# A transformer block with linear attention and a routed feed-forward: the attention loop written out, and two engines' orders within a tile rearranged

### What is the reference?

```python
h = layernorm(x) * (1 + ca) + sa
q, k, v = split(h @ qkv_w + qkv_b)                 # 16 heads of 8
q1 = relu(einsum('bhld,hdm->bhlm', q, proj)); k1 = relu(einsum('bhld,hdm->bhlm', k, proj))
context = einsum('bhlm,bhlmd->bhld', q1, cumsum(k1 x v, axis=2))
norm = einsum('bhlm,bhlm->bhl', q1, cumsum(k1, axis=2))
x = x + ga * ((context / (norm + 1e-6)) @ out_w + out_b)
h = layernorm(x) * (1 + cb) + sb
e = argmax(h @ gate_w.T + gate_b + expert_bias)     # one expert a token
x = x + gb * (relu(h @ w1[e] + b1[e]) @ w2[e] + b2[e])
```

### Which lines change?

`steps` writes every step out and no longer opens a loop. The `settled` calls in the attention steps, an increment of a semaphore that nobody waits for, are dropped. On VectorE, the reciprocal and the normalisation of x1 go ahead of the first mask; the five later gate operations go from steps 2 and 6 to steps 3 and 7, behind the masks; the value add goes ahead of the first norm's normalisation. On TensorE, the first half of the natural keys goes ahead of the transpose of the normalised output. The core of the diff (a line of three dots stands for what is left out):

```diff
-        def steps(engine, body, first, last, lo=1):
-            hi = GROUPS - 1
-            for n in range(first, lo * UNROLL):
-                body(n, n // UNROLL, n % UNROLL, lambda k, n=n: 0 <= n + k < TILES)
-            with engine.Fori(lo, hi) as i:
-                for u in range(UNROLL):
-                    body(i * UNROLL + u, i, u, lambda k: True)
-            for n in range(hi * UNROLL, last + 1):
+        def steps(body, first, last):
+            for n in range(first, last + 1):
                 body(n, n // UNROLL, n % UNROLL, lambda k, n=n: 0 <= n + k < TILES)
...
-                    settled(act)
...
# VectorE
-                if exists(0):
-                    mask(0)
                 if exists(-2):
                     dve.wait_ge(s["std2_done"], n - 1)
                     v.reciprocal(std2[:, 1:2], std2[:, 0:1]).then_inc(s["ln2_steps"], 1)
                     dve.wait_ge(s["ln2_steps"], 5 * (n - 2) + 4)
                     wait(dve, s["h_steps"], 2 * (n - 3) + 1)
-                    settled(dve)
                     v.tensor_scalar(xn2[:, :], stage[(u - 2) % UNROLL][:, COL_X:COL_X + E], mv2[:, 0:1], std2[:, 1:2],
                                     ALU.subtract, ALU.mult).then_inc(s["ln2_steps"], 1)
                 if exists(0):
+                    mask(0)
                     mask(1)
...
-                if u in (2, 6) and exists(-6):
+                if u in (3, 7) and exists(-7):
                     team = 2 * gr - 1 + u // TEAM
                     r = 6 * team
...
                     dve.wait_ge(s["gate_steps"], r + 1)
                     v.reduce_max(top[:, :], logits[:, :, :], AX.X).then_inc(s["gate_steps"], 1)
...
+                if u in (2, 6) and exists(-6):
...
+                    v.tensor_tensor(logits[:, :, :], ...).then_inc(s["gate_steps"], 1)
+                if exists(3):
+                    t, k = n + 3, (u + 3) % 4
+                    dve.wait_ge(s["qkv_ready"], t + 1)
+                    wait(dve, s["o_ready"], n)
+                    v.tensor_tensor(vaug[k]..., m1_ps[:, 2 * P:3 * P]..., vb_row..., ALU.add).then_inc(s["v_done"], 1)
                 if exists(4):
                     t, k = n + 4, (u + 4) % UNROLL
                     dve.wait_ge(s["std1_done"], t + 1)
                     v.reciprocal(std1[:, 1:2], std1[:, 0:1]).then_inc(s["ln1_steps"], 1)
...
-                if exists(3):
...
-                    v.tensor_tensor(vaug[k]..., m1_ps[:, 2 * P:3 * P]..., vb_row..., ALU.add).then_inc(s["v_done"], 1)
# TensorE
+                if exists(1):
+                    pe.wait_ge(s["feat_done"], 2 * (n + 1) + 1)
+                    natural_keys(0)
                 if exists(-1):
                     pe.wait_ge(s["norm_steps"], 3 * (n - 1) + 3)
                     if gates:
                         pe.wait_ge(s["gate_steps"], 6 * (2 * gr - 1 + u // TEAM) + 1)
                     tp(m2_ps[:, 0:P], o_n[:, :, :].rearrange("p h d -> p (h d)")).then_inc(s["onT_ready"], 1)
-                if exists(1):
-                    pe.wait_ge(s["feat_done"], 2 * (n + 1) + 1)
-                    natural_keys(0)
```

More of the change, by code:

```diff
@@ L315, in step @@
                     sp.wait_ge(s["ln1_steps"], 4 * (n - 2) + 4)
-                    settled(sp)
                     sp.wait_ge(s["xg_done"], n - 1)
-                    settled(sp)
                     sp.dma_start(x_in[k][:, :], x_t[bass.ds((n + 6) * P, P), :]).then_inc(x_loaded[k], 16)
@@ L325, in step @@
                         sp.wait_ge(s["split_steps"], 4 * t + done)
-                        if k == 0:
-                            settled(sp)
                         sp.dma_start(parts_dram[par, :, k, :, :],
                                      parts[par][:, k, :, :].rearrange("p q t -> p (q t)")).then_inc(s["parts_out"], 16)
-                    settled(sp)
                     sp.wait_ge(s["parts_out"], 48 * t + 48)
-                    settled(sp)
                     wait(sp, s["nat_ready"], 2 * n + 2)
@@ L347, in step @@
                     load_experts(range(n * EXPERTS // UNROLL, (n + 1) * EXPERTS // UNROLL))
-            steps(sp, step, FIRST, LAST)
+            steps(step, FIRST, LAST)
             sp.wait_ge(s["table_steps"], PAD_I_KNOWN)
@@ L422, in step @@
                     wait(pool, s["parts_out"], 48 * n + 48)
-                    settled(pool)
                     g.tensor_copy(parts[par][:, 0, :, :], qkT[:, par, :, :]).then_inc(s["split_steps"], 1)
@@ L479, in step @@
                     pool.wait_ge(s["h_steps"], 2 * t + 2)
-                    settled(pool)
                     pool.wait_ge(s["payload_done"], 2 * t + 2)
                     pool.wait_ge(s["ln2_steps"], 5 * t + 1)
-                    settled(pool)
                     g.indirect_dma_start(out=dispatch[:, :], out_offset=bass.IndirectOffsetOnAxis(ap=slot_i[:, u:u + 1], axis=0),
                                          in_=stage[u][:, :], in_offset=None).then_inc(scattered[u], 16)
-            steps(pool, step, FIRST, LAST)
+            steps(step, FIRST, LAST)
             pool.wait_ge(s["table_steps"], PADS_KNOWN)
@@ L601, in _ @@
             act.wait_ge(s["dve_setup"], SETUP_EPS)
-            steps(act, step, FIRST, LAST)
+            steps(step, FIRST, LAST)
             act.wait_ge(s["table_steps"], PAD_I_KNOWN)
@@ L708, in step @@
                 if exists(0):
+                    mask(0)
                     mask(1)
+                if u in (3, 7) and exists(-7):
+                    team = 2 * gr - 1 + u // TEAM
+                    r = 6 * team
+                    dve.wait_ge(s["gate_steps"], r + 1)
+                    v.reduce_max(top[:, :], logits[:, :, :], AX.X).then_inc(s["gate_steps"], 1)
+                    dve.wait_ge(s["gate_steps"], r + 2)
+                    v.tensor_tensor(same[:, :, :], logits[:, :, :], top[:, :, None].to_broadcast([P, TEAM, EXPERTS]),
+                                    ALU.is_equal).then_inc(s["gate_steps"], 1)
+                    dve.wait_ge(s["gate_steps"], r + 3)
+                    v.tensor_tensor(score[:, :, :], same[:, :, :], expert_rank[:, None, :].to_broadcast([P, TEAM, EXPERTS]),
+                                    ALU.mult).then_inc(s["gate_steps"], 1)
+                    dve.wait_ge(s["gate_steps"], r + 4)
+                    v.reduce_max(best[:, :], score[:, :, :], AX.X).then_inc(s["gate_steps"], 1)
+                    dve.wait_ge(s["gate_steps"], r + 5)
+                    wait(dve, s["rank_steps"], 5 * team - 2)
+                    v.tensor_tensor(onehot[:, :, :], expert_rank[:, None, :].to_broadcast([P, TEAM, EXPERTS]),
+                                    best[:, :, None].to_broadcast([P, TEAM, EXPERTS]), ALU.is_equal).then_inc(s["gate_steps"], 1)
                 if exists(4):
@@ L739, in step @@
                                     gbias[:, None, :].to_broadcast([P, TEAM, EXPERTS]), ALU.add).then_inc(s["gate_steps"], 1)
[L740 to L753, removed]
+                if exists(3):
+                    t, k = n + 3, (u + 3) % 4
+                    dve.wait_ge(s["qkv_ready"], t + 1)
+                    wait(dve, s["o_ready"], n)
+                    v.tensor_tensor(vaug[k][:, 0:HEADS * VH].rearrange("p (h d) -> p h d", h=HEADS)[:, :, 0:HD],
+                                    m1_ps[:, 2 * P:3 * P].rearrange("p (h d) -> p h d", h=HEADS),
+                                    vb_row[:, :].rearrange("p (h d) -> p h d", h=HEADS), ALU.add).then_inc(s["v_done"], 1)
                 if exists(4):
@@ L833, in _ @@
             setup(v.tensor_copy(gwT[:, 0:EXPERTS], m2_ps[:, 0:EXPERTS]))
-            steps(dve, step, FIRST + 3, LAST)
+            steps(step, FIRST + 3, LAST)
             n_table = [PADS_KNOWN]
@@ L1088, in step @@
                     mm(m2_ps[:, P:2 * P], onT[:, :], wo_now[:, :], start=True, stop=True).then_inc(s["proj_ready"], 1)
-            steps(pe, step, FIRST, LAST)
+            steps(step, FIRST, LAST)
             def ffn(m, gr, u, exists):
```

### Where does the old version spend its time?

How to read it: one execution, slowest core, us unless ns; L and a number is a source line. 1 busy time by engine, 2 the same in 40 slices (tenths; PEclk the granted TensorE clock), 3 DMA queues, 4 the chain that set the end, 5 groups by cost and what they waited for, 6 DMA issues and landing times.

```text
span 774.8 us, 31153 instructions
## 1 busy us (share of the span) xinstructions
PE 661.1 (85%) x9490; PEld 575.8 (74%) x9490; DVE 541.1 (70%) x1709; ACT 443.0 (57%) x1165; POOL 438.0 (57%) x824
## 2 busy tenths in 40 slices
PE   3699979979897999799799979899997179999994
PEld 2588767767776777677687867777775079999993
DVE  6377767766775777577677766777765548888984
ACT  2466556636664656466556636665653057777772
POOL 2254455646554565455555646456553448888884
PEclk9999999989998999999999989999999579999998
DMA  3666633432433333334333432433330455444540
GB/s 94 194 173 157 162 94 97 108 101 74 116 94 87 96 102 96 89 104 113 101 86 99 111 97 78 113 94 100 101 99 23 159 148 147 138 139 135 144 131 14
DMA packets 119235, 85.37 MB, mean 110 GB/s; under 512 B 15927, under 2 KB 113481, under 8 KB 118976
## 3 DMA queue, kind: packets, MB, share of 16 engines
q1 hardware_dynamic: 112144, 65.31, 32.1%
q0 software_dynamic: 6528, 17.72, 6.7%
q10 hardware_dynamic: 432, 0.61, 0.2%
HBM read 51.97 MB, written 32.16 MB: 109 GB/s over the span
## 4 chain that ended last, share of the span: by engine, by line
PE 61%; DVE 13%; issue 13%; ACT 4%; POOL 3%; DMA 3%; SPq 1%; DVEq 0%; POOLq 0%; ACTq 0%
PE ring L936 11%; PE m_ps L909 9%; PE ring L1105 8%; PE ring L1007 6%; PE o_ps L977 5%; PE f_ps L1115 4%; PE o_ps L1115 4%; PE f_ps L951 3%; PE o_ps L971 3%; PE ring L1046 2%; PE m_ps L1088 2%; DVE den L727 2%; DVE o_n L729 2%; DVE den L725 1%; POOL h_tmp L451 1%
## 5 line engine op out<-in xcount | busy, mean ns | idle before, releaser
L936 PE MATMUL ring<-qk 64*128 64x128 f32 x2048 | 144.2, 292 | 27.5 <-issue 17.0
L658 DVE TENSOR_TENSOR scoresT<-ring,causal 128x1024 f32<-128x1024 f32 x128 | 155.9, 1220 | 4.1 <-PE ring L936 3.9
L936 PEld LDWEIGHTS ring<-qk 64*128 64x128 f32 x2048 | 129.0, 199 | 38.4 <-issue 18.1
L588 ACT ACTIVATE qk<-ring 128x1024 f32<-128x1024 f32 x128 | 123.5, 1020 | 6.7 <-PE ring L1007 6.7
L424 POOL CAST parts<-qkT 128x256 bf16<-128x256 f32 x64 | 25.1, 393 | 150.5 <-ACT qkT L599 142.5
L507 POOL DMA_INDIRECT out_x<-scoresT,res_i x72 | 71.2, 989 | 29.8 <-issue 14.7
L1007 PE MATMUL ring<-stack,proj_st 96*128 96x256 bf16 x512 | 76.6, 274 | 7.3 <-DMA stack<-parts_dram 7.3
L484 POOL DMA_INDIRECT dispatch<-stage,slot_i x64 | 65.8, 1028 | 25.4 <-issue 17.9
L977 PE MATMUL o_ps<-scoresT,vaug 128*32 128x128 f32 x2048 | 79.7, 277 | 0.0
L451 POOL TENSOR_TENSOR h_tmp<-xn,mod_bc 128x128 f32<-128x128 f32 x64 | 29.3, 458 | 82.0 <-DVE xn L706 55.8
L665 DVE TENSOR_SCALAR kf<-ring 128x512 f32<-128x512 f32 x64 | 44.1, 689 | 39.3 <-PE ring L1046 21.0
(11 more groups left out here) (184 smaller groups left out, 1677.1 us busy)
## 6 DMA issues: line engine op xcount, KB each, us to landing
parts_dram<-parts SPq DMA_DIRECT2D x192, 64.0 KB
stack<-parts_dram SPq DMA_DIRECT2D x64, 192.0 KB, 2.9
stack<-parts_dram SPq DMA_DIRECT2D x64, 128.0 KB, 3.0
xt<-dispatch SPq DMA_DIRECT2D x36, 200.0 KB
qk<-dispatch SPq DMA_DIRECT2D x36, 200.0 KB
x_in<-in_L_attn_x SPq DMA_DIRECT2D x64, 64.0 KB, 2.7
stack<-parts_dram SPq DMA_DIRECT2D x64, 64.0 KB, 3.3
w_sb<-in_L_ffn_w SPq DMA_DIRECT2D x16, 256.0 KB, 3.3
```

The source lines that it names most:

```text
L588: a.activation(qk[nxt][:, 4 * k:4 * k + 4, :, :].rearrange("p j s t -> p (j s t)"), ring[:, bank:bank + 2, :].rearrange("p b c -> p (b c)" ...
L658: v.tensor_tensor(scoresT[cur][:, k, :, :, :].rearrange("p h j t -> p (h j) t"), ring[:, bank:bank + 2, :].rearrange("p h (j t) -> p (h j) ...
L936: last = mm(ring[:, bank + h, P * (j % 4):P * (j % 4) + P], qk[cur][rows, j, 1, :], qk[cur][rows, j, 0, :], start=True, stop=True, tile_po ...
```

### How long did it take before?

| | before |
|---|---|
| median of three runs (lowest to highest) | 779.52 us (778.93 to 780.27) |
| the profiled execution's own time | 776.47 us |
| its span in the trace | 774.8 us |
| mean granted TensorE clock | 0.956 |
| TensorE busy (matmul) | 661.1 us, 85% |
| VectorE busy | 541.1 us, 70% |
| ScalarE busy | 443.0 us, 57% |
| GpSimd busy | 438.0 us, 57% |

### Did it help?

Faster: a run takes 4.6% less time than it did.

The changed kernel takes 742.65 us (median of four runs, 738.76 to 749.68) against 779.22 us for the kernel before in the same measurement: ratio 0.954, 95% interval 0.946 to 0.962. It is 36.6 us faster; the forecast was 733 us, from 715 to 755 us. The expert stage did not move by itself: its first matmul comes at 588.2 us instead of 625.3 us, so that all of the gain lies ahead of it.

A forecast was written before the change was run, and what follows sets the result against it. Attention was taken as bound by a loop of hand-offs between TensorE and VectorE, with TensorE nearly full between them. The terms summed as 25 + 10 + 9 + 8 - 6 = 46 us, so 733 us, range 715 to 755 us.

The forecast's parts named there:

- The loop's back edges: Attention loop's five repeats: idle issue and slow first scores, 5 x (3.45 + 1.57) = 25 us gained by writing out.
- The value add ahead of the gate: VectorE in gate tiles: an earlier value add frees ScalarE's keys and the second half of the scores, 10 us gained.
- x1's norm and the natural keys: Norm ahead of masks halves TensorE's staged-tile wait, 9 us; natural keys fill most of the normalised output's wait, 8 us.
- a charge of 6: Attention tiles: the chain through kf, norm, masks and features becomes tightest, costing 0.1 us a tile, 6 us.
- The strongest way to a slower kernel: Root and hand-offs on all 64 tiles' chain, 57 us, plus 25 us of straight-code fetch stalls: about 810 us.

### Why the prediction held in the sum and missed in its terms

The time lay within 10 us of the forecast, but of the forecast's terms one was too small, one had the wrong sign and two were too large, and one cause of the gain was not among them. The main cause of the measured gain is the attention loop written out: done alone, it brought the kernel from 778 to 740.71 us; with the idle increments dropped as well, to 732.74 us. The new orders as a whole then cost 10 us of it (742.65 us). That the sum came out near is in part luck: the loop and the increments gave 45 us where 25 were forecast, and the value add with the gate's operations missed its term by 24 us the other way.

In what follows a step is the work of one tile, from one tile's state matmuls to the next tile's; its place, 0 to 7, is counted in its group of eight.

- **The loop's back edges, said to be worth 25 us: mis-sized.** The edges themselves were read correctly: the step that holds one took 12.75 to 13.48 us and takes 8.00 us as straight code, together 26 us in five. But writing out gave 37 us, because the steps inside the loop that hold no edge were longer too: those at places 1 to 6 of a group took 8.17, 9.19, 8.16, 8.61, 7.94 and 9.19 us and take 7.82, 8.89, 8.00, 8.25, 7.71 and 8.88 us without it, 1.7 us a pass and so about 10 us in six passes. The forecast looked only at the edge.
- **The dropped increments, not priced: 8.0 us.** The forecast did not name them. With them in straight code the kernel took 740.71 us, without them 732.74 us. On VectorE one stood between the reciprocal of x1's deviation and the normalisation that uses it, and the second started 0.14 us earlier without it (0.33 to 0.19 us from start to start). The Trainium skill's page "Perfetto Trace Analysis", section "Sequencer Loop", says that an engine's instructions are pushed into a queue and wait there, while a control instruction starts executing in microcode. The shorter hand-off fits that if the increment is such a control instruction, which no run here shows.
- **The value add ahead of the gate, said to be worth 10 us: this step failed.** It costs 13.8 us: with the gate and the value add put back alone the kernel took 728.88 us. The forecast counted the wait that the move removes (the second half of the scores waiting for ScalarE's `kf`, and it is removed: steps 2 and 6 went from 8.88 to 8.04 us) and never asked where the five gate operations go. They went ahead of the first norm's statistics in steps 3 and 7, where ScalarE's root and, behind it in ScalarE's order, the copy of the features stand on the chain: these steps went from 7.99 to 9.29 us. Each kind has 14 such steps among attention's, so that is 14 x 1.30 = 18 us lost against 14 x 0.84 = 12 us won; TensorE's clock, which dropped to half after that wait in four places of the profiled run, adds about 1.6 us in each, of which the next step gives back 0.4 us. That is 11 of the 12.4 us between the two profiled runs. With the statistics alone moved ahead of the five operations the kernel took 721.08 us, steps 3 and 7 took 8.34 us, and none of those four places was slow: the cause is shown. So placed, the move is worth 7.8 us (728.88 to 721.08 us): the forecast had the removed wait about right and left out the wait that the move made. What the value add and the gate's operations each bring was not tried apart.
- **x1's norm and the natural keys, said to be worth 17 us less a charge of 6: mis-sized.** Put into the kernel with the loop written out and the increments dropped, they gave 3.9 us together (732.74 to 728.88 us). The norm alone gave 3.2 us. Of TensorE's 18.4 us of waiting for GpSimd's staged tile, writing out the loop and dropping the increments had already taken it to 8.8 us; the norm took it to 3.7 us, and a new wait of about 3 us for the masks came, of the kind that the charge was for. The natural keys took away 12.3 us of waiting for the normalised output and gave nothing that can be told from zero in the time (729.50 to 728.88 us): TensorE then waited more for ScalarE's copies, for the transposed output (`onT`) 4.5 instead of 1.7 us and for the features (`qk`) 2.8 us. The forecast took a wait's total for its price.
- **The range** held, since 742.65 us is between 715 and 755 us. The runs of the changed kernel spread by 11 us, and their times follow the granted clock (738.76 us at 0.962, 749.68 us at 0.942); the written-out kernels without the long wait in steps 3 and 7 spread by 0.5 to 2.4 us.
- **The strongest way to a slower kernel**, a root on the chain in all tiles and stalls of straight code, did not come: in straight code TensorE never stood still for as much as 2.2 us between 100 and 530 us, and the norm's early place was a small gain.

### What carries over to other kernels?

When an operation is moved off one chain, find whose wait it now stands in: five small operations ahead of another engine's in-order root cost 1.3 us a step, about their length together (1.1 us), and moving the two operations of the statistics past them was worth 21.6 us. A wait's total in the list is not the price of its removal: 12.3 us of waiting went for nothing that the time shows, for the engine waits in the next place for the same chain, while the back edges' 17.0 us of waiting cost 26 us, for slow scores came behind them. Price a loop by comparing a whole step inside it with the same step as straight code, not by its back edge alone.

### What did the runs show of the hardware that was not expected?

This hardware loop cost more than its jumps: 37 us, of which 26 us came in five back edges of about 5.2 us (3.1 to 3.5 us without a TensorE instruction, and 1.5 to 1.8 us by which the scores behind took longer at a lower clock) and the rest inside the steps. The windows of the kernel before at one edge (start and end, length; busy us and instructions of TensorE, its weight loads, VectorE, ScalarE, GpSimd; granted clock; DMA share, GB/s):

```profile
311.20:314.60 3.40, 0.00 (x0) 0.00 (x0) 0.98 (x3) 0.16 (x1) 2.05 (x4) 0.97 0.39 106
314.60:318.20 3.60, 3.58 (x36) 3.46 (x40) 2.50 (x9) 0.29 (x1) 0.00 (x0) 0.55 0.40 106
```

The Trainium skill's page "Advanced Engine Details and Errata", section "Control Flow Timing", gives about 51 ns for a branch; the 3.4 us here are far more than that, so a branch of that length does not account for them. What does, the DMA records suggest. The queues' packets, MB and share from 311.2 to 320.2 us, first in the kernel before, then with the loop written out and nothing else:

```profile
q8 instruction: 3, 0.05, 2.3%
...
q8 instruction: 1, 0.02, 0.7%
```

At each of the five edges this instruction queue moves three packets of 16 KB within 9 us; without the loop no 9 us between 150 and 520 us hold three. The first starts 0.5 to 0.7 us after TensorE stops, and TensorE goes on 1.5 to 1.6 us after it has ended, at all five edges. So code seems to be loaded again at the jump; no run changed that, and the cause of the stretch is not shown. Why steps without an edge are longer in the loop (its waits compare against registers instead of constants) was not tried apart.

An increment that nobody waits for is not free: those of the attention steps, taken out of straight code, gave 8.0 us.

TensorE need not have stood still throughout before its clock fell: in the kernel after it was busy 1.38 of 2.40 us and 1.44 of 2.00 us, and was granted 0.50 in the 2 us behind them.
